# An adaLN block with a ternary feed-forward layer: a flag formed by GpSimd instead of by TensorE and VectorE

**Profile.** How to read it: one execution, slowest core, us unless ns; L and a number is a source line. 1 busy time by engine, 2 the same in 40 slices (tenths; PEclk the granted TensorE clock), 3 DMA queues, 4 the chain that set the end, 5 groups by cost and what they waited for, 6 DMA issues and landing times.

```text
span 174.5 us, 2549 instructions
## 1 busy us (share of the span) xinstructions
PE 167.5 (96%) x892; PEld 128.4 (74%) x892; DVE 102.6 (59%) x216; ACT 80.9 (46%) x113; POOL 27.7 (16%) x32
## 2 busy tenths in 40 slices
PE   6889999979999999999999999999999999999992
PEld 6855554455468888888888888888888888888781
DVE  6778966990783999414855554437544313442574
ACT  3034005508999958755466442553425534252200
POOL 1233321930039310000000000007400000000000
PEclk9999999999999999999999999999999999999999
DMA  5999976999999501443000000001500000000014
GB/s 168 359 407 401 405 212 185 411 405 355 414 389 337 159 0 34 103 95 114 29 0 4 0 4 0 4 0 62 184 4 0 4 0 4 2 4 0 4 60 180
DMA packets 12789, 23.99 MB, mean 138 GB/s; under 512 B 3072, under 2 KB 5376, under 8 KB 12384
## 3 DMA queue, kind: packets, MB, share of 16 engines
q1 hardware_dynamic: 11056, 22.03, 35.1%
q10 hardware_dynamic: 1712, 1.66, 3.1%
HBM read 19.74 MB, written 2.11 MB: 125 GB/s over the span
## 4 chain that ended last, share of the span: by engine, by line
PE 80%; DMA 8%; DVE 5%; SPq 4%; issue 1%; ACT 0%; ACTq 0%
PE bank L935 46%; PE bank L1005 20%; PE bank L906 8%; DMA modw<-in_mod_gate 5%; DMA xt<-in_x 3%; SPq L246 3%; PE bank L813 2%; PE bank L991 2%; PE bank L885 2%; DVE wffn L576 1%; DVE xn L556 1%; DVE bns L542 1%; DVE xt L803 0%; SPq L263 0%; DVE xn L717 0%
## 5 line engine op out<-in xcount | busy, mean ns | idle before, releaser
L935 PE MATMUL bank<-ht,whi_gu 128*128 128x512 f32 x352 | 83.5, 391 | 0.0
L935 PEld LDWEIGHTS bank<-ht,whi_gu 128*128 128x128 f32 x352 | 65.6, 188 | 13.7 <-issue 0.5
L698 DVE SCALAR_TENSOR_TENSOR awork<-bank,scal,awork 128x512 f32<-128x512 f32 x22 | 16.5, 750 | 50.9 <-PE bank L935 47.6
L1005 PE MATMUL bank<-whi_dn,in_split 128*128 128x512 f32 x148 | 37.2, 391 | 0.0
L504 ACT ACTIVATE awork<-bank,scal 128x512 f32<-128x512 f32 x22 | 15.2, 689 | 45.3 <-PE bank L935 45.3
L1005 PEld LDWEIGHTS bank<-whi_dn,in_split 128*128 128x128 f32 x148 | 27.6, 188 | 6.0
L906 PE MATMUL bank<-awork,wffn 128*128 128x512 f32 x64 | 30.5, 603 | 0.2 <-ACT wffn L427 0.2
L449 ACT ACTIVATE whi_gu<-wffn 128x1024 fp32r<-128x1024 f32 x22 | 23.3, 1058 | 6.6 <-PE bank L935 6.6
L906 PEld LDWEIGHTS bank<-awork,wffn 128*128 128x128 f32 x64 | 11.0, 190 | 10.3 <-issue 9.0
L707 DVE TENSOR_TENSOR in_split<-awork,in_split 128x512 fp32r<-128x512 f32 x21 | 16.5, 785 | 0.7
L442 ACT ACTIVATE junk<-wffn 128x1536 uint8<-128x1536 uint16 x11 | 16.2, 1476 | 0.2
(11 more groups left out here) (75 smaller groups left out, 109.6 us busy)
## 6 DMA issues: line engine op xcount, KB each, us to landing
wffn<-in_w_gu SPq DMA_DIRECT2D x10, 512.0 KB, 11.7
modw<-in_mod_ln SPq DMA_DIRECT2D x6, 512.0 KB, 7.1
wffn<-in_w_down SPq DMA_DIRECT2D x10, 256.0 KB, 13.1
xt<-in_x SPq DMA_DIRECT2D x8, 256.0 KB, 6.3
modw<-in_mod_gate SPq DMA_DIRECT2D x2, 1024.0 KB, 10.2
maskt<-in_att_mask SPq DMA_DIRECT2D x4, 256.0 KB, 8.0
awork<-in_att_w SPq DMA_DIRECT2D x4, 256.0 KB, 8.1
modw<-in_mod_ln SPq DMA_DIRECT2D x1, 1024.0 KB, 6.7
```

The costliest lines, as they stand in the source:

```text
L698: dve.scalar_tensor_tensor(inner[:, s % 2, :], bank[gu_bank(s, 1)][:, :], scal[:, c, 1:2], silu_g[:, s % 2, :], ALU.mult, ALU.mult).then_i ...
L935: return pe.matmul(bank[gu_bank(s, u)][:, :], w, h, start=(k == 0 and part == 0), stop=(k == KT - 1 and part == 1))
L1005: last = pe.matmul(bank[4 + t][:, :], h, w, start=(c == 0 and part == 0), stop=(c == C - 1 and part == 1))
```

**Old kernel.**

| what | value |
|---|---|
| median of the runs | 175.96 us |
| the profiled execution's own time | 176.29 us |
| its span | 174.5 us |
| TensorE matmul busy | 167.5 us (96%) |
| VectorE busy | 102.6 us (59%) |
| ScalarE busy | 80.9 us (46%) |
| GpSimd busy | 27.7 us (16%) |
| share of TensorE in the chain that ended last | 80% |
| VectorE, largest sums of each partition, 3 times | 0.16, 0.15 and 0.12 us; starts at 46.18, 59.64 and 80.57 us |
| TensorE's sequencer, load of a flag, 3 times | 0.31 us typical, 0.49 us the longest; starts at 48.2 (first) to 83.7 us (last) |
| GpSimd, idle between its instructions at 37.08 and 50.77 us | 12.71 us |

**Computes.**

```python
mod = (_silu(L0_c) @ L0_wmod).reshape(L0_c.shape[0], 6, 1, -1)
sa, ca, ga, sb, cb, gb = (mod[:, 0], mod[:, 1], mod[:, 2], mod[:, 3], mod[:, 4], mod[:, 5])
ga = (2 * (ga >= 0) - 1) * jnp.maximum(jnp.abs(ga), 0.25)
gb = (2 * (gb >= 0) - 1) * jnp.maximum(jnp.abs(gb), 0.25)
h = _layernorm(x, axis=-1) * (1 + ca) + sa
x = x + ga * attn(h)            # data @ (weight * block mask).T, 512 x 512
h = _layernorm(x, axis=-1) * (1 + cb) + sb
x = x + gb * ffn(h)
# ffn: gate = (h @ Wg.T) * ag, up = (h @ Wu.T) * au, out = ((silu(gate) * up) @ Wd.T) * ad
```

**Change tried.** GpSimd finds the largest of each group's 128 values (`tensor_reduce` along the partition axis, 128x1 to 1x1) and compares it with zero. The three products with ones on TensorE, the three reads on VectorE, and the copy of the column of ones in the fast format (one VectorE instruction) are left out. On GpSimd the two instructions for flag 0 stand after the last reciprocal deviation of batch 0 and ahead of the fill of the last weight chunk. Those for flags 1 and 2 stand after the first and the second reciprocal deviation of batch 1. TensorE loads each flag at the same place in its program as before.

```diff
--- before.py
+++ after.py
@@ -27,6 +27,7 @@
 ACT = mybir.ActivationFunctionType
 AX_X = mybir.AxisListType.X
 AX_XY = mybir.AxisListType.XY
+AX_C = mybir.AxisListType.C
 
 P = 128
 D = 512
@@ -120,8 +121,8 @@
         rstd = sb("rstd", [P, 2 * NB, TT])
         mhalf = sb("mhalf", [P, TT])
         chk = sb("chk", [P, C])
-        flagv = sb("flagv", [P, len(GROUPS)], F32R)
-        onecol_r = sb("onecol_r", [P, 2], F32R)
+        flagv = sb("flagv", [P, len(GROUPS)])
+        flagm = sb("flagm", [1, len(GROUPS)])
         flags = sb("flags", [1, len(GROUPS)], I32)
 
         gates = maskt[:, :, :].bitcast(F32)
@@ -214,9 +215,8 @@
 
         checked = sem("checked")
         flagv_ok = sem("flagv_ok")
-        flag_done = sem("flag_done")
+        flag_max = sem("flag_max")
         flag_ok = sem("flag_ok")
-        ones_r_ok = sem("ones_r_ok")
         wgu_hi = sem("wgu_hi")
         wd_hi = sem("wd_hi")
         gate_mm = sem("gate_mm")
@@ -357,6 +357,14 @@
                 pool.wait_ge(att_read, n + 1)
                 pool.tensor_tensor(xt[:, n, :], xt[:, n, :], xn[:, t, :], ALU.add).then_inc(x1_ok, 1)
 
+            def make_flag(g):
+
+                pool.wait_ge(flagv_ok, g + 1)
+                pool.tensor_reduce(flagm[0:1, g:g + 1], flagv[:, g:g + 1], AX_C, ALU.max).then_inc(flag_max, 1)
+                pool.wait_ge(flag_max, g + 1)
+                pool.tensor_scalar(flags[0:1, g:g + 1], flagm[0:1, g:g + 1], 0.0, None, ALU.is_gt)\
+                    .then_inc(flag_ok, 1)
+
             inverse_deviation(0, 0)
             inverse_deviation(0, 1)
             mask_weights(0)
@@ -369,9 +377,13 @@
                 for t in range(TT):
                     add_to_x(b, t)
                 inverse_deviation(2 + b, 0)
+                if b == 1:
+                    make_flag(1)
                 inverse_deviation(2 + b, 1)
+                if b == 1:
+                    make_flag(2)
                 if b == 0:
-
+                    make_flag(0)
                     pool.wait_ge(att_done, NB * TT)
                     pool.memset(wffn[:, C - 1, :], 0.0).then_inc(tail_zero, 1)
             for n in range(BY_POOL):
@@ -682,11 +694,6 @@
                 dve.tensor_reduce(flagv[:, g:g + 1], chk[:, a:z], AX_X, ALU.max)\
                    .then_inc(flagv_ok, 1)
 
-            def read_flag(g):
-                dve.wait_ge(flag_done, g + 1)
-                dve.tensor_scalar(flags[0:1, g:g + 1], bank[3][0:1, 0:1], 0.0, None, ALU.is_gt)\
-                   .then_inc(flag_ok, 1)
-
             def ffn_inner(s):
                 c = s % C
                 if s == 0:
@@ -756,20 +763,14 @@
             split(9)
             flag_vector(0)
             split(10)
-            read_flag(0)
             split(11)
-            dve.tensor_copy(onecol_r[:, :], onecol[:, 0:1].to_broadcast([P, 2])).then_inc(ones_r_ok, 1)
             for s in range(STEPS):
                 if s == 0:
                     for t in range(TT):
                         gate_linear(1, t)
                 if s in FLAG_VECTOR_AT:
                     flag_vector(FLAG_VECTOR_AT[s])
-                    if s > 1:
-                        read_flag(FLAG_VECTOR_AT[s])
                 ffn_inner(s)
-                if s == 1:
-                    read_flag(1)
                 if s == 0:
                     stats(3, 0)
                     stats(3, 1)
@@ -908,18 +909,6 @@
                 if k == KT - 1:
                     last.then_inc(att_done, 1)
 
-            def flag_sum(g):
-                pe.wait_ge(flagv_ok, g + 1)
-                if g == 0:
-                    pe.matmul(bank[3][0:1, 0:1], flagv[:, 0:1].bitcast(F32), onecol[:, 0:1],
-                              start=True, stop=True).then_inc(flag_done, 1)
-                    return
-                if g == 1:
-                    pe.wait_ge(ones_r_ok, 1)
-                    pe.wait_ge(inner_ok, 2)
-                pe.matmul(bank[3][0:1, 0:2], flagv[:, g:g + 1], onecol_r[:, :], start=True, stop=True)\
-                  .then_inc(flag_done, 1)
-
             general = []
 
             def load_flag(g):
@@ -1108,9 +1097,6 @@
                         transposes(10)
                     if (k, t) == (2, 3):
                         transposes(11)
-                    if (k, t) == (3, 0):
-                        pe.wait_ge(modc_ok, SETS)
-                        flag_sum(0)
                     if (k, t) == (3, 3):
                         load_flag(0)
 
@@ -1122,9 +1108,6 @@
                     gate_up_first()
                 else:
                     gate_up(s)
-                for g in range(1, len(GROUPS)):
-                    if s == GROUPS[g][0] - 1:
-                        flag_sum(g)
                 if LAG <= s < STEPS - HELD + LAG:
                     down(s - LAG)
             down_last()
```

**Estimate beforehand.** TensorE was taken to bound the kernel from 47 us on; removing the three products with ones frees 0.12 + 0.13 + 0.13 = 0.38 us, so 175.96 - 0.38 = 175.6 us, with a range of 175.1 to 177.3 us.

**Outcome.** The edit hardly moved the run time (-0.35%).

With the change the kernel took 175.50 us (median of 14 runs, 175.10 to 176.11), against 176.31 us for the kernel before (14 runs, 175.35 to 178.21). The ratio is 0.9965, with a 95% interval of 0.9951 to 0.998: 0.62 us less, between 0.35 and 0.86 us. The profiled execution of the kernel after was its slowest, 176.11 us with a span of 174.3 us, so the two spans (174.5 and 174.3 us) say little; stretches of the two traces are compared instead.

What follows compares the result with a forecast made beforehand.

Steps and rivals of the forecast that it cites:

- The first product: Product with ones for flag 0, among the last attention products on TensorE: priced at its own piece, 0.12 us.
- The other two products: Second and third products with ones on TensorE: 0.13 us each, from eight output products behind taking 1.94 against 1.81 us.
- Nothing for VectorE's reads and copy: VectorE reads and copy left out: 0.15 us each, on no chain, so no gain counted.
- All of it should reach the end: The whole 0.38 us freed on TensorE reaches the end, as only TensorE stands on the chain until the last reads.
- Flags 1 and 2 have more room: TensorE pieces before their branches run to 67 and beyond 85 us; partition values are ready at 59.8 and 80.7 us.
- The deadline of flag 0: Flag 0 may come at about 49.3 us, before the first feed-forward weight load at 50.12 us.
- The price of the two GpSimd instructions: GpSimd's reduction and comparison for a flag: priced like the nearest small operation, 0.76 us, two ending near 48 us.
- Up to nearly four times that price nothing is lost: Flag 0 on GpSimd: some 2.9 us of room for the two instructions, with 0.76 us as the operation's price.
- The first-call risk: GpSimd's reduction over 128 partitions, or its first call, takes 4 to 5 us; with milder forms, a quarter of the chances.
- The strongest way to the other side: Slow reduction: flag 0 near 51.3 us, TensorE still about 2 us, 177.6 us total; with milder forms, a quarter chance.

**Why the prediction was right, and which terms were off.**

The main cause of the measured outcome (ratio 0.9965, 0.9951 to 0.998) is the time that the three small products with ones took on TensorE, which bounds the kernel without a break from the last attention products to the last reads of the outputs. With the products put back, unread, together with the copy of the column of ones that two of them use, and with the flags still made by GpSimd, the ratio to the kernel before was 1.0002 (0.9988 to 1.0015) and the whole gain was gone.

- **The time and the range.** The prediction was 175.6 us (175.1 to 177.3), within 0.5% as the likeliest case; measured were 175.50 us, and by the ratio 0.62 us less than before (0.35 to 0.86). The forecast gain of 0.38 us lies at the low end of that interval. That 175.6 and 175.50 are so close is in part luck: the kernel before took 176.31 us in the 14 runs and not the 175.96 us of the sum, so against it the median fell by 0.81 us.
- **The first product: mis-sized.** "The first is a piece of 0.12 us" took the small product's own piece of the chain for its price. The products behind it also took 0.19 us longer (2.77 us for six, 0.43 us each elsewhere), so it cost 0.31 us. With flag 0 alone formed by GpSimd the chain lost 0.30 us; with four such products in the kernel each cost 0.31 us.
- **The other two products: right.** They were priced by what the eight products behind them took with and without them, 1.94 and 1.81 us, and not by their own pieces of the chain, which are 0.00 us. With ten such products in the kernel each cost 0.13 us.
- **Nothing for VectorE's reads and copy: right for the reads.** The reads stayed out when the products were put back, and no gain remained. The copy came back with the products, so no run prices it alone; it took 0.16 us on VectorE and stands in no chain.
- **"All of it should reach the end": nearly.** The terms give 0.31 + 0.13 + 0.13 = 0.57 us. The chain to the last reads shrank by 0.49 us: 0.07 us went because flag 1 comes late, which showed when it was formed earlier, and 0.04 us, in the first 48 feed-forward products, remain unexplained. These make 0.46 us, and the rest is the precision of such readings.
- **"Flags 1 and 2 have more room": wrong for flag 1.** The room was taken up to 67 us, the end of gate and up of step 3; the branch stands ahead of these products, whose weight load was due near 63.04 us. The flag came at 62.06 us, behind a reciprocal deviation and slowed by VectorE, and the weight load came 1.16 us after it, 0.18 us late. For flag 2 the room was there: it was ready at 81.69 us, ahead of a branch behind 85 us.
- **The deadline of flag 0: too late by 0.6 us.** The prediction allowed 0.82 us from flag to weight load (50.12 less 49.3); with flag 0 made late by repeats of its reduction the traces showed 1.42 us. The flag was due near 50.13 - 1.42 = 48.7 us and was ready at 47.59 us, so the margin was 1.1 us.
- **The price of the two GpSimd instructions: over-sized, and its room misread.** They took 0.31 and 0.49 us, about half of the two times 0.76 us that were taken from the nearest operation. "Up to nearly four times that price nothing is lost" divides the room of 2.9 us by one instruction; for the two of them it was nearly twice the price.
- **The first-call risk did not come about.** In the trace of the kernel after, the first reduction took 0.31 us and started 0.08 us after its input. The Trainium skill, GPSIMD Engine Reference, section "Instruction dispatch", gives approximately 6 us more for the first call to a freshly loaded GpSimd kernel; nothing of the kind was paid here.
- **The strongest way to the other side: right at full clock, and without a term for the clock.** The prediction had a flag near 51.3 us, about 2 us of standstill and 177.6 us. With eight repeats of the reduction flag 0 came at 50.57 us, in an execution that was 0.8 us ahead of that of the kernel before, so at 51.3 us by its times. TensorE was idle for 2.40 us, and this execution, at full clock, took 177.96 us. But the median of six was 180.37 us (ratio 1.0257): four others had a lower mean clock and took some 2.5 us more. That the idle time lowered their clock is likely, since with twelve repeats the profiled execution showed the clock at 1.2 GHz from about 54.5 to 57.9 us, behind 3.92 us of idle time, but none of the four was profiled.

**What to carry to other kernels.**

Price a small instruction on a bounding engine by the distance between its neighbours with and without it, not by its own piece: here a piece of 0.12 us cost 0.31 us, and one of 0.00 us cost 0.13 us. Have a value that steers a branch on TensorE ready well over 1.4 us before the first weight load behind the branch, and look for the deadline at that load, not at the end of the step. If it is late by microseconds, expect to pay for the idle time and possibly again in clock.

**What the runs showed of the hardware.**

- GpSimd's maximum over 128 partitions of one value each took 0.31 us alone, and 0.53, 1.00 and 0.80 us for three in a row that ran while VectorE did its casts and subtractions; the same instruction took 0.32 us right after. A comparison of a single value took 0.21 us alone, 0.49 us beside a cast and 0.68 us beside a subtraction. Beside VectorE's three-operand product with one input in PSUM, the times stayed at 0.31 and 0.20 us. The Trainium skill, SBUF — State Buffer, section "Who interferes with whom", states that VectorE instructions in 2-port modes, which casts can enter, contend with GpSimd, and that those with two SBUF inputs contend with a GpSimd instruction that reads SBUF; the rows agree.
- TensorE's sequencer took 0.50 us for the first load of a flag and 0.31 us for the others. Where the flag was what TensorE waited for, it was 1.42 us from the ready flag to the first weight load behind its branch for flag 0, with eight and with twelve repeats of its reduction, and 1.16 us for flag 1.
- An idle time of 3.92 us on TensorE was followed by products at full clock (2.4 GHz) from 53.84 us, at 0.50 (1.2 GHz) from about 54.5 to 57.9 us, and at full clock again. One of 2.40 us was followed by 1.00 in the one execution that was profiled; four others of the same kernel had mean clocks of 0.988 to 0.990.
- A product with ones in the full 32-bit format, 128x1 by 128x1, cost TensorE 0.31 us among large products, and one in the fast format, 128x1 by 128x2, 0.13 us.
